# Centring and router sums of the value weights in one product of 130 columns

### What does this kernel compute?

```python
x = x + tanh(g_xattn[0]) * _wkv(time_decay, time_first, layernorm(x), ctx_2048)   # 512 tokens, 8 batches, 1024 wide
x = x + tanh(g_ffn[0]) * ffn(layernorm(x))

# ffn, on h = silu(conv of two tokens)
q, k, v, g = silu(h @ Wq), h @ Wk, h @ Wv, h @ Wg       # 1024 x 512, 512, 1024, 1024; 16 heads
q, k = rotary(q), rotary(k)
logits = einsum('bhld,hdr->bhlr', v, router_w)          # two routes per head
scores = softmax(logits); onehot = one_hot(argmax(scores))
qk = causal(einsum(q * scores * onehot / cumsum(onehot), k * onehot)) * HDK ** -0.5
o = einsum('bhlm,bhmd->bhld', qk, v)
o = (o - mean(o)) / sqrt(var(o) + EPS)                  # per head of 64
out = (silu(g) * o) @ Wout
```

### Which lines change?

- The centring matrix and the two router columns of a head pair stand side by side in one operand of 130 columns, four pairs to a value unit, built by GpSimd (128 columns) and ScalarE (two columns). One product per 128 rows takes the place of two.
- The results lie in two pairs of PSUM banks (four before, of one bank each), and the turned block in one bank (two before). ScalarE also copies the router sums to SBUF.
- TensorE issues the transposes of block m ahead of the products of block m - 1, and the orders of ScalarE and VectorE around the blocks are new. The split of the query unit now stands behind the last value block.
- The sums of the two out units move from the first step to the second, in four parts each; their bound rows, scales and the first gate's product go with them.

```diff
 def turn_block(m):
-    after(pe, s_vtc, m - 1)
+    after(pe, s_vtc, m)
     for n in range(4):
-        last = nc.tensor.transpose(ps_o[m % 2][:, n * P:(n + 1) * P], ...
+        last = nc.tensor.transpose(ps_turn[:, n * P:(n + 1) * P], ...
 def centre_block(m):
-    after(pe, s_vhi, m - 3)
-    after(pe, s_vlo, m - 3)
+    after(pe, s_vlo, m - 1)
     for n in range(4):
-        block = turned[m % 2][:, n * P:(n + 1) * P]
-        nc.tensor.matmul(ps_v[m % 4][:, n * P:(n + 1) * P], block, centring, start=True, stop=True)
-        pair = 4 * u + n
-        last = nc.tensor.matmul(ps_s[1][:, kc * H + 2 * pair:kc * H + 2 * pair + 2], block,
-                                routers[:, 2 * pair:2 * pair + 2], start=True, stop=True)
+        last = nc.tensor.matmul(ps_v[m % 2][:, n, 0:BW], turned[m % 2][:, n * P:(n + 1) * P],
+                                blocks[m // KC][:, n, :], start=True, stop=True)
 def split_centred(m):
-    A(hi_of(u)[:, kc * HALF:(kc + 1) * HALF], ps_v[m % 4][:, :], ACT.Copy, scale=sw[:, u:u + 1]).then_inc(s_vhi, 1)
+    A(hi_of(u)[...], ps_v[m % 2][:, :, 0:P], ACT.Copy, scale=sw[:, u:u + 1]).then_inc(s_vhi, 1)
+    A(w_route[:, kc * H + 8 * u:kc * H + 8 * u + 8]..., ps_v[m % 2][:, :, P:BW], ACT.Copy).then_inc(s_vr, 1)
 # TensorE, ahead of the pipeline
-turn_block(0)
-turn_block(1)
-for m in range(KC):
-    centre_block(m)
-    turn_block(m + 2)
...
+for m in range(2 * KC):
+    turn_block(m)
...
+    if m:
+        centre_block(m - 1)
+centre_block(2 * KC - 1)
 # TensorE, second step
+    project(ps_g[1], h_hi, h_lo, UK, s_kp, 0)
+    if i == 1:
+        bound_row(8)
+    project(ps_g[1], h_hi, h_lo, UK, s_kp, 1)
...
+    project(ps_g[0], h_hi, h_lo, UV, s_vp, 0)
+    if i == 1:
+        bound_row(9)
+    project(ps_g[0], h_hi, h_lo, UV, s_vp, 1)
+    if i == 1:
+        pe.wait_ge(s_wall, 10)
+        gate_max_turn(0)
 # ScalarE: out units in four parts, from the second step
+    for c in range(4):
+        A(last_sink, stage_of(u)[:, part], ACT.Abs, accum_out=mx4[:, n:n + 1]).then_inc(s_wpart, 1)
 # ScalarE, the end of the blocks
 split_centred(13)
-split_unit(2)
 bound_unit(3)
-copy_turned(14)
-copy_turned(15)
 split_centred(14)
 split_centred(15)
+split_unit(2)
 seed(1)
 split_unit(3)
 # VectorE, the end of the blocks
 lo_block(13)
-numerator_turn(1)
-lo_unit(2)
 spread(4)
 numerator_terms(1)
-set_scale(4)
 lo_block(14)
 lo_block(15)
+lo_unit(2)
+set_scale(4)
 route_bound()
```

More of the change, by code:

```diff
@@ L140, in flamingo_layer @@
         turned = (x_ring[:, 2, 0:HALF], x_ring[:, 2, HALF:C])
-        centring = x_ring[:, 3, 0:P]
-        ones, diag = x_ring[:, 3, P:2 * P], x_ring[:, 3, 2 * P:3 * P]
-        routers = x_ring[:, 3, 3 * P:3 * P + 4 * HG]
+        BW = P + 2
+        blocks = [t[:, 0:4 * BW].rearrange("p (b n) -> p b n", b=4) for t in (tmp, v)]
+        less_mean = x_ring[:, 3, 2 * P:3 * P]
+        ones, diag = x_ring[:, 3, 0:P], x_ring[:, 3, P:2 * P]
         router_rows = [x_ring[0:2 * HG, 3, (4 + n) * P:(5 + n) * P] for n in range(3)]
@@ L192, in flamingo_layer @@
         r_inv = col(1)
-        mx2 = col(2)
+        mx4 = col(8)
         r_sum = col(H)
@@ L200, in flamingo_layer @@
         ps_t = (bank("ps_t0"), bank("ps_t1"))
-        ps_g = (bank("ps_g0"), bank("ps_g1"))
+        ps_gg = ctx.enter_context(nc.psum_tensor("ps_g", [P, 2 * HALF], F32))
+        ps_g = (ps_gg[:, 0:HALF], ps_gg[:, HALF:2 * HALF])
         ps_s = (bank("ps_s0"), bank("ps_s1"))
-        ps_o = (bank("ps_o0"), bank("ps_o1"))
-        ps_v = (ps_g[0], ps_g[1], ps_t[0], ps_t[1])
+        ps_oo = ctx.enter_context(nc.psum_tensor("ps_o", [P, 2 * HALF], F32))
+        ps_o = (ps_oo[:, 0:HALF], ps_oo[:, HALF:2 * HALF])
+        ps_v = [pair[:, :].rearrange("p (b n) -> p b n", b=4) for pair in (ps_gg, ps_oo)]
+        ps_turn = ps_s[1]
         s_const, s_w = sem("const_loaded"), [sem(f"weight_loaded{n}") for n in range(NU)]
@@ L352, in _ @@
                 sp.dma_start(dst, src).then_inc(s_tables, 16)
+            for n in range(2):
+                sp.dma_start(router_rows[n], router[n:n + 1, :].rearrange("o (m n) -> (o m) n", n=P)).then_inc(s_router, 16)
             load_v(0)
             load_unit(0)
-            for n in range(2):
-                sp.dma_start(router_rows[n], router[n:n + 1, :].rearrange("o (m n) -> (o m) n", n=P)).then_inc(s_router, 16)
             load_unit(1)
@@ L484, in first_step @@
                 scores(0)
[L485 to L490, removed]
+                for g in range(2):
+                    values_ready(0, g)
+                    values(0, g)
             def step(i, slot, main, nxt, nxt2, prev, prev2):
@@ L499, in step @@
                     project(ps_g[0], h_hi, h_lo, UQ, s_qp, 1)
-                if prev:
+                if prev and i > 1:
                     gate_max_turn(p)
@@ L643, in _ @@
             nc.tensor.transpose(ps_t[1][:, 0:2 * HG], router_rows[2], ident[0:2 * HG, 0:2 * HG]).then_inc(s_rdt, 1)
-            turn_block(0)
-            turn_block(1)
-            bound_row(1)
-            for m in range(KC):
-                centre_block(m)
-                turn_block(m + 2)
[L650 to L661, removed]
+            for m in range(2 * KC):
+                turn_block(m)
+                if m == 2:
+                    bound_row(1)
+                if m == 6:
+                    bound_row(2)
+                if m == 9:
+                    xn_transposes(0, False)
+                if m == 14:
+                    bound_row(3)
+                if m:
+                    centre_block(m - 1)
+            centre_block(2 * KC - 1)
             pipeline(step, first_step)
@@ L708, in routers_by_dim @@
                 act.wait_ge(s_rdt, 1)
[L709 to L713, removed]
+                act.wait_ge(s_cm, 5)
+                for u in range(2):
+                    for k in range(2):
+                        part = slice(k * DV, (k + 1) * DV)
+                        A(blocks[u][part, :, P + k], ps_t[1][part, HG * u:HG * (u + 1)], ACT.Copy).then_inc(s_rtab, 1)
             def bound_unit(u):
                 act.wait_ge(s_w[u], 16)
-                after(act, s_wsum, u)
+                after(act, s_wsum, min(u, UO))
                 if u < UG:
@@ L733, in copy_turned @@
                 after(act, s_vm, m - 1)
-                A(turned[m % 2], ps_o[m % 2][:, :], ACT.Copy).then_inc(s_vtc, 1)
+                A(turned[m % 2], ps_turn[:, :], ACT.Copy).then_inc(s_vtc, 1)
             def split_centred(m):
@@ L808, in step @@
                 if i == 1:
+                    bound_unit(6)
+                if main:
+                    copy_q(i)
+                if i == 1:
+                    bound_unit(7)
+                if main:
+                    copy_logits(i)
+                    copy_k(i)
+                if i == 1:
                     split_unit(6)
                 if main:
-                    copy_q(i)
-                    copy_logits(i)
-                    copy_k(i)
                     route_prob(i)
@@ L896, in _ @@
             routers_by_dim()
-            bound_unit(0)
             copy_turned(0)
             copy_turned(1)
+            bound_unit(0)
+            copy_turned(2)
             act.wait_ge(s_seed_c, 3)
             seed(0)
-            for m in range(4):
-                split_centred(m)
-                copy_turned(m + 2)
+            split_centred(0)
+            copy_turned(3)
+            split_centred(1)
             polynomial(0)
-            for m in (4, 5):
-                split_centred(m)
-                copy_turned(m + 2)
+            copy_turned(4)
+            split_centred(2)
+            copy_turned(5)
+            split_centred(3)
+            bound_unit(1)
+            copy_turned(6)
+            split_centred(4)
+            copy_turned(7)
+            split_centred(5)
+            copy_turned(8)
             split_centred(6)
+            normed_x(0, 0)
+            copy_turned(9)
             split_centred(7)
[L911 to L914, removed]
             exp_k(1, 1)
+            copy_turned(10)
             split_centred(8)
+            copy_turned(11)
             split_centred(9)
@@ L952, in spread @@
                     dve.wait_ge(s_rw, 2)
-                else:
[L954 to L957, removed]
+                elif u < UO:
+                    dve.wait_ge(s_wsum, u + 1)
+                else:
+                    dve.wait_ge(s_wpart, 4 * (u - UO + 1))
+                    V.tensor_reduce(mx[:, u:u + 1], mx4[:, 4 * (u - UO):4 * (u - UO + 1)], AX_X, ALU.add).then_inc(s_mx4, 1)
+                    dve.wait_ge(s_mx4, u - UO + 1)
                 after(dve, s_row, n)
@@ L977, in lo_block @@
                 u, kc = UV + m // KC, m % KC
[L978 to L981, removed]
+                lo, hi = (a[:, kc * HALF:(kc + 1) * HALF].rearrange("p (b n) -> p b n", b=4)
+                          for a in (lo_of(u), hi_of(u)))
+                dve.wait_ge(s_vr, m + 1)
```

(33 more changed lines are left out.)

79 lines of the change are left out of this document (34 added, 45 removed).

### Where does the old version spend its time?

One profiled execution on the slowest core, in us unless ns is written; L12 is line 12 of the kernel. 1 busy time (PEld: TensorE's weight loads), 2 busy tenths in 40 slices (PEclk: granted clock), 3 DMA queues, 4 the chain that ended last, 5 costly groups with the idle time before them and its releaser, 6 DMA issues.

```text
span 1686.6 us, 37718 instructions
## 1 busy us (share of the span) xinstructions
PE 1618.3 (96%) x15898; PEld 856.7 (51%) x15898; DVE 1503.8 (89%) x1989; ACT 734.6 (44%) x947; POOL 720.4 (43%) x709
## 2 busy tenths in 40 slices
PE   5868899999999999999999999999999999999997
PEld 4754345555545555555555555555555555555553
DVE  6459999999999999999999999999999999999942
ACT  3557444444344444444343444444343444443320
POOL 1102544445545544445555544445555444445421
PEclk9999799999999999999999999999999999999998
DMA  9410011001011111111111111111111111111001
GB/s 266 142 58 13 14 39 39 26 27 39 26 39 39 39 39 36 27 28 36 29 39 39 39 38 31 27 34 31 34 39 39 39 38 28 28 36 27 25 14 26
DMA packets 23297, 69.74 MB, mean 41 GB/s; under 512 B 2248, under 2 KB 2520, under 8 KB 23128
## 3 DMA queue, kind: packets, MB, share of 16 engines
q1 hardware_dynamic: 23128, 67.33, 14.3%
HBM read 50.55 MB, written 16.78 MB: 40 GB/s over the span
## 4 chain that ended last, share of the span: by engine, by line
PE 83%; DVE 2%; issue 0%; ACT 0%; DVEq 0%
PE ps_g L408 25%; PE ps_g L409 24%; PE ps_g L412 24%; PE ps_o L616 4%; PE ps_s L601 2%; PE ps_o L400 2%; PE ps_t L400 2%; PE ps_t L558 1%; PE ps_t L577 0%; PE ps_t L566 0%; PE ps_s L573 0%; DVE fb L1025 0%; DVE seg L1032 0%; DVE fb L1042 0%; DVE x_ring L1164 0%
## 5 line engine op out<-in xcount | busy, mean ns | idle before, releaser
L408 PE MATMUL ps_g<-big,h_hi 128*128 128x512 f16 x1536 | 587.2, 382 | 4.5 <-DVE h_lo L1248 2.5
L409 PE MATMUL ps_g<-big,h_hi 128*128 128x512 f16 x1536 | 586.4, 382 | 0.0
L412 PE MATMUL ps_g<-big,h_lo 128*128 128x512 f16 x1536 | 586.0, 382 | 0.0
L408 PEld LDWEIGHTS ps_g<-big,h_hi 128*128 128x128 f16 x1536 | 156.4, 102 | 176.1 <-issue 10.0
L412 PEld LDWEIGHTS ps_g<-big,h_lo 128*128 128x128 f16 x1536 | 151.1, 98 | 184.2 <-issue 5.3
L409 PEld LDWEIGHTS ps_g<-big,h_hi 128*128 128x128 f16 x1536 | 151.1, 98 | 165.0 <-issue 4.4
L1426 POOL TENSOR_TENSOR small<-small 128x1 f32<-128x1 f32 x64 | 12.1, 189 | 495.9 <-DVE small L1015 486.5
L1445 POOL TENSOR_TENSOR vx<-vx,ek 128x1024 f32<-128x1024 f32 x32 | 75.9, 2373 | 309.3 <-DVE fa L1025 294.3
L408 PE MATMUL ps_g<-big 128*128 128x512 f16 x512 | 196.5, 384 | 3.9 <-DVE big L1108 3.7
L409 PE MATMUL ps_g<-big 128*128 128x512 f16 x512 | 195.7, 382 | 0.0
L412 PE MATMUL ps_g<-big 128*128 128x512 f16 x512 | 195.6, 382 | 0.0
(11 more groups left out here) (181 smaller groups left out, 2906.4 us busy)
## 6 DMA issues: line engine op xcount, KB each, us to landing
x_ring<-in_x SPq DMA_DIRECT2D x32, 512.0 KB
vx<-in_ctx SPq DMA_DIRECT2D x32, 512.0 KB
out<-x_ring SPq DMA_DIRECT2D x31, 512.0 KB
big<-in_wv SPq DMA_DIRECT2D x2, 2048.0 KB, 15.4
big<-in_wg SPq DMA_DIRECT2D x2, 2048.0 KB, 18.2
big<-in_wout SPq DMA_DIRECT2D x2, 2048.0 KB, 19.5
big<-in_wq SPq DMA_DIRECT2D x1, 2048.0 KB, 20.5
big<-in_wk SPq DMA_DIRECT2D x1, 2048.0 KB, 24.8
```

The lines of the kernel that those rows point to most:

```text
L408: nc.tensor.matmul(dst[:, :], hi, hi_of(u)[:, kc * HALF:(kc + 1) * HALF], start=(kc == 0), stop=False)
L409: nc.tensor.matmul(dst[:, :], hi, lo_of(u)[:, kc * HALF:(kc + 1) * HALF], start=False, stop=False)
L412: last = nc.tensor.matmul(dst[:, :], lo, hi_of(u)[:, kc * HALF:(kc + 1) * HALF], start=False, stop=(kc == KC - 1))
```

### What were the times without the change?

| what | us |
|---|---|
| median of three runs | 1687.36 |
| profiled execution, its own time | 1688.38 |
| its span in the trace | 1686.6 |
| TensorE busy | 1618.3 (96%) |
| VectorE busy | 1503.8 (89%) |
| ScalarE busy | 734.6 (44%) |
| GpSimd busy | 720.4 (43%) |
| TensorE busy in 20 to 120 us | 76.2 of 100 |
| VectorE busy in 120 to 160 us | 37.6 of 40 |
| ScalarE busy in 120 to 160 us | 28.4 of 40 |

### What did the forecast say?

TensorE's transposes and products were taken to pace the value blocks, and TensorE to be full from the second step on. Key projection 22 to 23 us earlier, first step 2 to 3 less, second about as much more: 24 us less, 1663 us (1651 to 1673).

### Faster or slower?

Change in run time: -1.2%.

The changed kernel takes 1667.66 us (median of four runs, 1666.96 to 1668.42), beside 1686.97 us for the kernel before (four runs): a ratio of 0.9884, 95% interval 0.9867 to 0.9902, or 19.3 us less. The profiled execution's span is 1666.3 us (1686.6 us before).

The account below looks back on a forecast made before the run.

Parts of the forecast that it names:

- A block on TensorE: Value blocks: without the two-column products a block costs TensorE about 0.89 + 1.73 = 2.6 us, 1.55 us less.
- Waits between the blocks: Value blocks: ScalarE's three sums of 3.6 us and the recurrence's work still interrupt, about 18 us; last block centred near 88 us.
- a loop of 2.8 us: Value blocks: two undrained blocks at most and one bank for the turned block make the drain close a 2.8 us loop.
- Block 0 "hardly moves": Start of the value blocks: VectorE finished block 0 at 31.6 us before, and that time hardly moves.
- The key projection: After the blocks and the exposed query remainder (4.8 us): begins near 103 us, not 125.67 us, 22 to 23 us earlier.
- The first step: Step after the blocks, full on VectorE: loses 2 to 3 us of bounds, so gets shorter by that.
- The second step: Step that receives the moved bounds: gains about as much time as the first loses, 2 to 3 us.
- Its strongest way to the other side: Drain and exposed unit remainders hold blocks at 4.2 us, second step's waits for out units' scales add 4 us: 1691 us.

### Why was the prediction right?

The prediction was a gain of 24 us, to 1663 us; the kernel took 1667.66 us, 19.3 us less than before. The main cause is the one it named: TensorE set the pace of the sixteen value blocks, and the two-column products were more than a third of that work (1.55 of 4.17 us a block). With each 130-column product cut again into two, and nothing else undone, the kernel took 1678.86 us, 11.2 us of the gain were lost, and the query projection started 13.1 us later.

- **A block on TensorE, predicted 2.6 us and not 4.17 us.** At the old pace it measured 1.73 + 0.85 = 2.58 us. What was not foreseen is that the pace doubles in many blocks: products of 0.43 us become products of 0.22 us. TensorE's work up to the query projection fell from 72.07 to 36.91 us, and at 1.55 us a block only 25 us of those 35 were expected.
- **Waits between the blocks, predicted 18 us over a loop of 2.8 us, the last block centred at 88 us.** The last products started at 79.69 us, and where no long wait stood between them (47.88 to 52.88 us) the blocks followed each other every 2.4 to 2.6 us. TensorE waited 32.5 us between the first transposes and the query projection, 10 us more than before, so much of the saved work came out as waiting. The loop through the two pairs of PSUM banks was not the worst of it: with two bound rows issued one block later on TensorE, and the banks as they are, the query projection started 6.2 us earlier and the kernel took 1660.04 us.
- **Block 0 "hardly moves".** The prediction let VectorE finish the first block at the old time. It finished 2.3 us later, because ScalarE's first sum was put behind two copies. With the sum put first again it ended 1.7 us earlier, but the query projection only 0.2 us: the step was wrong and cost next to nothing.
- **The key projection, predicted near 103 us, 22 to 23 us earlier.** It started at 98.43 us, 27.2 us earlier. The query projection, which comes ahead of it, started 25.5 us earlier. This term was too small.
- **The first step, called full on VectorE and predicted 2 to 3 us shorter for the sums that leave it.** VectorE's work there fell by 3.7 us (48.23 and 44.55 us), but the step does not end with it: at its end VectorE waits for the high part of h from ScalarE, 2.44 us before and 3.06 us after. It was 0.4 us shorter (56.08 and 56.44 us), and with the sums put back it was only 0.8 us longer. ScalarE's 8 us of sums (157.0 to 165.2 us of the kernel before) ran beside a projection for which ScalarE had to wait anyway; taken out, they leave an idle of 8.49 us before the second gate copy. In the changed kernel's profile this projection, moreover, took 6.96 us, eight of its 24 products at 0.43 us, where it took 5.27 us before; in eight other kernels with the same code of that step the step took 53.25 to 56.20 us, in five of them under 53.9 us. So the 2 to 3 us show in some profiles and not in this one; why is open.
- **The second step, predicted to give back about as much.** This is the term that was mis-sized: it measured 6.8 us (65.25 and 58.45 us), and about 5 us in six other kernels with the same code of that step (63.3 to 63.7 us). The prediction counted the moved instructions and not the place where TensorE meets them. A bound row stood in the middle of the key projection, VectorE reached the sum it needs 8.2 us after it was ready, and TensorE waited 5.71 us. With the sums put back into the first step the second took 58.50 us, and the kernel 1663.31 us.

So 25.5 us won in the blocks, 0.4 us in the first step and 6.8 us lost in the second make 19.1 us. The prediction had 22 to 23, 2 to 3, and a loss of 2 to 3: one term too small and two too kind, which came out 5 us off. That the sum is this near is in part luck. TensorE's work fell by 10 us more than expected and its waits grew by as much; and the gain in the blocks, which the prediction put down to the two-column products alone, is theirs for about one half.

Its strongest way to the other side had blocks held at 4.2 us by the drain and 4 us of new waits in the second step. The second half happened, with 5.71 us at one row. The first did not in the changed kernel but is not far off: with the products issued ahead of the next transposes, and ScalarE's order left as it is, most blocks went through copy, split and remainder in a row and took 5.14 us, and the kernel took 1686.80 us.

What stays open: of the 25.5 us, 12.4 remain when the two-column products are there. TensorE then works 8.1 us less than in the kernel before, with the high pace in some blocks, and waits 4.2 us less; which part of the new order brings this was not tried alone. One part can be read from the traces: before, the query unit's split and the key unit's sum stood ahead of ScalarE's copies of the last two blocks, and TensorE waited 8.13 us for these copies; now it waits 6.99 us for the query remainder. The turning ahead of blocks is neither shown nor excluded as a cause. The kernel without it, with ScalarE's order to match, took 1666.29 us, about as long as the changed one, but in it the products of two blocks no longer stood behind bound rows; the kernel that turns ahead and has that too took 1660.04 us.

### What carries over to other kernels?

A float32 product of two columns cost TensorE 0.39 us of a pair's 0.82 us here, nearly as much as the 128 columns beside it, so columns that multiply the same block as a wide product does belong into that product. When work is moved to another stage, look not at its length but at the instruction that waits for it in order: one bound row ahead of its time in TensorE's queue cost 5.71 us in one place, and two of them 5.02 and 5.42 us in another, and with those two one block later the kernel took 1660.04 us in place of 1667.66 us. Where two engines hand blocks to each other in fixed orders, change both orders or neither: TensorE's alone cost 19 us, and ScalarE's to match gave that back.

### What did the runs show of the hardware?

In these traces the busier TensorE had the lower pace. Here is the stretch from 28 to 60 us, first of the kernel before, then of the changed one:

```profile
28.00:60.00 32.00, 32.00 (x155) 31.79 (x154) 16.17 (x24) 11.30 (x17) 1.13 (x4) 1.00 0.55 184
```

```profile
28.00:60.00 32.00, 19.21 (x120) 16.83 (x120) 23.94 (x37) 21.85 (x41) 2.23 (x8) 0.84 0.61 199
```

Before, the engine was busy in all of these 32 us and kept to 0.43 us a product throughout; the clock column reads 1.00 there although the pace is that of the lower level, 1.2 GHz (512 columns of float16 in 0.43 us at 116 us, and in 0.22 us, that is at 2.4 GHz, five microseconds later). In the changed kernel's trace the same projection at 0.43 us, from 90 to 95 us, reads 0.50, so the column of the first trace is not to be relied on there. After, it was busy in 19.21 us and went at 0.22 us in much of them. The Trainium skill (page "TensorE: Matmul & The Clock Gate", section "What's actually happening") has the two levels, and the higher one as the release of a throttle by activity. The two paces agree with it, 0.43 and 0.22 us; in the kernel before, 32 us of an engine that the trace shows as busy did not bring the higher one.

With the two-column products put back, the pace rose at 64.7 us, right behind twelve transposes in a row, and stayed up through four blocks that had the same two-column products:

```profile
62.23 1.09 PE L439 MATMUL ps_s<-ident,big 128*128 128x128 f32 x4
63.12 1.78 PE L408 MATMUL ps_t<-ident,vx 128*128 128x128 f32 x8
64.73 0.39 PE L452 MATMUL ps_g<-big,x_ring 128*128 128x128 f32 x2
64.95 0.28 PE L453 MATMUL ps_g<-big,x_ring 128*128 128x2 f32 x2
65.10 0.47 PE L452 MATMUL ps_g<-big,x_ring 128*128 128x128 f32 x2
```

At the higher level a pair starts every 0.44 us (65.10 to 65.54), at the lower every 0.85 us. The pace also differed between kernels in code that they share: the last gate projection of the first step took 6.96 us in the changed kernel and 5.27 us with the two bound rows one block later, some 50 us after the only difference in the code. One profile of a stage of 55 us should therefore not be read to better than 3 us.
